# Down products of the expert layers, four units behind the up products in place of three

**Trace summary.** The page is one execution under the profiler, slowest core; times in us unless marked ns, Lnnn a source line. Parts: engine busy times, 40 slices in busy tenths (PEclk is TensorE's granted clock), DMA queues, the critical chain, the costliest instruction groups (busy, mean ns, idle before and its releaser), DMA issues.

```text
span 566.7 us, 20953 instructions
## 1 busy us (share of the span) xinstructions
PE 480.7 (85%) x7918; PEld 388.0 (68%) x7918; DVE 443.3 (78%) x1005; ACT 381.6 (67%) x707; POOL 310.6 (55%) x360
## 2 busy tenths in 40 slices
PE   0579799976997799888898997789889999999994
PEld 0468689865886366666666666466559798889983
DVE  6789797644788858989898988968349685679997
ACT  4788487754675166667777775667667676678884
POOL 7777477733576154575757242446623740677772
PEclk9999899999999579999999998999989999999998
DMA  8997767636888102131313645131125555863332
GB/s 261 322 331 213 216 124 165 154 108 154 169 142 193 33 22 90 46 101 35 98 40 96 192 131 164 54 101 41 40 66 122 161 134 130 153 166 101 84 85 62
DMA packets 125951, 72.28 MB, mean 128 GB/s; under 512 B 51872, under 2 KB 118688, under 8 KB 125856
## 3 DMA queue, kind: packets, MB, share of 16 engines
q1 hardware_dynamic: 118944, 56.78, 38.3%
q0 software_dynamic: 6912, 14.17, 10.0%
HBM read 18.88 MB, written 34.87 MB: 95 GB/s over the span
## 4 chain that ended last, share of the span: by engine, by line
PE 44%; DVE 25%; issue 11%; DMA 6%; POOL 6%; ACT 6%; SPq 1%; DVEq 0%; POOLq 0%; ACTq 0%
DVE negmax L1461 10%; PE bank L1685 7%; PE bank L1686 7%; PE bank L1687 7%; DVE pt L1320 4%; PE bank L1941 4%; PE bank L1822 3%; PE bank L1824 3%; PE bank L1830 3%; POOL yg L738 3%; DVE X L1337 3%; DMA pt<-sorted_x 3%; PE bank L2003 2%; ACT pt L1074 2%; PE bank L1971 2%
## 5 line engine op out<-in xcount | busy, mean ns | idle before, releaser
L738 POOL DMA_INDIRECT yg<-sorted_y,row x108 | 113.3, 1049 | 110.5 <-PE bank L1980 40.2
L1074 ACT ACTIVATE pt<-bank 128x768 f32<-128x768 f32 x128 | 103.7, 810 | 72.2 <-PE bank L1980 69.1
L1461 DVE TENSOR_REDUCE negmax<-bank 128x6 f32<-128x768 f32 x128 | 121.9, 955 | 27.3 <-PE bank L1958 25.6
L724 POOL DMA_INDIRECT sorted_x<-xs,row x108 | 113.2, 1048 | 51.6 <-issue 21.7
L1328 DVE SCALAR_TENSOR_TENSOR pt<-bank,pt 128x512 f32<-128x512 f32 x122 | 84.2, 690 | 57.9 <-PE bank L1687 44.3
L939 ACT ACTIVATE pt<-bank 128x512 f32<-128x512 f32 x122 | 72.8, 597 | 34.8 <-PE bank L1687 33.2
L1320 DVE TENSOR_TENSOR pt<-pt 128x512 f16<-128x512 f32 x122 | 83.3, 683 | 0.1
L945 ACT ACTIVATE pt<-pt 128x512 f16<-128x512 f32 x122 | 76.1, 624 | 1.1 <-DVE pt L1328 1.1
L1941 PE MATMUL bank<-zc 63*64 63x128 f16 (+1 forms) x1024 | 48.4, 266 | 29.8 <-DVE negmax L1461 26.8
L1822 PE MATMUL bank<-w2h,pt 128*128 (+1 forms) x488 | 69.8, 220 | 2.2 <-issue 1.8
L1824 PE MATMUL bank<-w2l,pt 128*128 (+1 forms) x488 | 69.1, 220 | 0.0
(11 more groups left out here) (184 smaller groups left out, 1297.7 us busy)
## 6 DMA issues: line engine op xcount, KB each, us to landing
sorted_y<-yb SPq DMA_DIRECT2D x82, 128.0 KB
sorted_x<-zeros SPq DMA_DIRECT2D x2, 2944.0 KB, 14.0
zc<-qk_rows SPq DMA_DIRECT2D x72, 64.0 KB
qk_rows<-qksplit SPq DMA_DIRECT2D x16, 256.0 KB, 3.3
sorted_x<-zeros SPq DMA_DIRECT2D x1, 2432.0 KB, 12.6
sorted_x<-zeros SPq DMA_DIRECT2D x1, 2176.0 KB, 9.6
X<-x_in SPq DMA_DIRECT2D x8, 256.0 KB, 5.3
zc<-w_up SPq DMA_DIRECT2D x8, 256.0 KB, 5.4
```

The costliest lines, as they stand in the source:

```text
L724: ps.indirect_dma_start(out=sorted_x[s], out_offset=bass.IndirectOffsetOnAxis(ap=row[:, s, k, t:t + 1], axis=0), in_=xs[:, R0[s] + t, :], ...
L738: ps.indirect_dma_start(out=yg[:, a % D_YG, k, :], out_offset=None, in_=sorted_y[s], in_offset=bass.IndirectOffsetOnAxis(ap=row[:, s, k, t ...
L1074: s_.activation(pt[:, hg, (u % 2) * 768:(u % 2 + 1) * 768].rearrange("p (a n) -> p a n", a=2), bank[:, B_ST:B_ST + 2, 0:384], ACT.Exp, sca ...
L1461: v_.tensor_reduce(negmax[:, q % 2, k], bank[:, b0:b0 + 2, 0:384].rearrange("p a (s k) -> p a s k", k=P), AX.X, ALU.max, negate=True).then ...
```

**Old kernel.**

| what | us |
|---|---|
| median of 3 runs | 569.88 |
| the profiled execution: its own time | 568.5 |
| its span in the trace | 566.7 |
| busy in the span: TensorE, VectorE, ScalarE, GpSimd | 480.7, 443.3, 381.6, 310.6 |
| 66 to 101 us (first layer, set 0): TensorE, VectorE busy of 35 | 34.36, 29.95 |
| 118 to 150 us (first layer, set 1): of 32 | 22.77, 13.85 |
| 150 to 168 us (first layer, set 1): of 18 | 17.93, 15.64 |
| 420 to 440 us (second layer begins): of 20 | 19.77, 17.22 |
| 440 to 505 us (second layer, routed tiles): of 65 | 62.66, 45.48 |
| 517 to 545 us (last dense units): of 28 | 27.78, 27.23 |

**Task.**

```python
def reference(x, WQ, WK, WV, WO, gate_w, w1, w2, w3):
    def ffn(x):                                   # 8 experts of hidden width 256, top 2 of 8
        flat = x.reshape(-1, 128)
        probs = softmax(flat @ gate_w.T)
        weights, idx = top_k(probs, 2)
        weights = weights / weights.sum(-1, keepdims=True)
        combine = sum(one_hot(idx, 8) * weights[..., None], axis=1)
        h1 = einsum('nd,ehd->neh', flat, w1)      # up products
        h3 = einsum('nd,ehd->neh', flat, w3)
        y = einsum('neh,edh->ned', silu(h1) * h3, w2)   # down products
        return einsum('ned,ne->nd', y, combine)
    x = x + 0.5 * ffn(layernorm(x))
    x = x + attention(layernorm(x))               # causal, 16 heads of 8
    x = x + 0.5 * ffn(layernorm(x))
    return x
```

**Patch.** LAG becomes 4: one more unit of up products, product and low part is made ahead at both starts, and each down product stands behind the up products four units later. BESIDE keeps 3, so that the work put between the units stays where it was relative to the down products. One of the nine additions before attention moves in among the first row maxima. The hidden parts have four buffers (`D_HID`), the banks of the up products two, as before.

```diff
--- before.py
+++ after.py
@@ -42,7 +42,7 @@
 TILES = 4
 GTOK = TILES * P
 CHUNKS = E * HID // P
-LAG = 3
+LAG, BESIDE = 4, 3
 HG = 4
 PAIRS = 8
 HALF = 64
@@ -384,7 +384,7 @@
             p = 1 if k >= T_DENSE[1] else 0
             return U_DENSE[p] + E * (k - T_DENSE[p]) + E - 1
-        EARLY = 9
+        EARLY = 8
         ADD_STEPS = RT[1] // 2
         GATHERS = ([(0, t, k) for t in range(RT[0]) for k in range(2)],
                    [(s, t, k) for s in (2, 3) for t in range(RT[s]) for k in range(2)])
@@ -392,10 +392,10 @@
         def gather_unit(p, d):
             return U_TILE[3] + 2 + 9 * d // 13 if p else U_TILE[1] + 2 + 7 * d // 10
-        ADDED = tuple(U_TILE[1] + n for n in (5, 7, 8, 9, 11, 15, 16, 18, 19))
+        ADDED = tuple(U_TILE[1] + n for n in (5, 7, 8, 9, 11, 15, 16, 18))
         assert len(ADDED) == EARLY and ADDED[-1] + LAG < U_SECOND
         assert gather_unit(0, len(GATHERS[0]) - 1) < U_SECOND
-        assert gather_unit(1, len(GATHERS[1]) - 1) + LAG < U_END
+        assert gather_unit(1, len(GATHERS[1]) - 1) + BESIDE < U_END
         def add_units(b):
@@ -578,16 +578,16 @@
                     store(*tile)
             def first_groups(k):
-                if k == NT[0] - 1:
+                if k == NT[0]:
                     for which in range(2):
                         keep_products(0, 0, which)
-                if k == NT[0] + 1:
+                if k == NT[0] + 2:
                     sp.wait_ge(zc_set, 64)
-                if NT[0] + 1 <= k < NT[0] + 4:
-                    n = 2 * (k - NT[0] - 1)
+                if NT[0] + 2 <= k < NT[0] + 5:
+                    n = 2 * (k - NT[0] - 2)
                     for side, r in (divmod(n, 3), divmod(n + 1, 3)):
                         stack_whole(0, 0, side, [r])
-                if k == Y_SECOND - LAG - 1:
+                if k == Y_SECOND - BESIDE:
                     for which in range(2):
                         keep_products(1, 1, which)
@@ -975,7 +975,7 @@
                     if i + LAG == NT[s] - 1 and s == 3:
                         block_copy(1, 0)
                     if beside:
-                        beside(i + LAG)
+                        beside(i + BESIDE)
             def dense(p, end, beside=None):
                 act.wait_ge(comb_done, p + 1)
@@ -1421,6 +1421,8 @@
             product(2)
             low_part(1)
             rows_low(0, 7)
+            product(3)
+            low_part(2)
             def second_set(n):
                 if n == 1:
@@ -1560,7 +1562,7 @@
             def paced_adds(unit):
                 for d, (s, t, k) in enumerate(GATHERS[1]):
-                    if k == 1 and unit == gather_unit(1, d) + LAG:
+                    if k == 1 and unit == gather_unit(1, d) + BESIDE:
                         add(s, t)
             def normalise(n, t):
@@ -1570,7 +1572,7 @@
                                  ALU.subtract, ALU.mult).then_inc(xn_dense, 1)
             def first_groups(unit):
-                slot = unit + LAG - U_TILE[0]
+                slot = unit + BESIDE - U_TILE[0]
                 if slot == 4:
                     dve.wait_ge(y_added, done(Y_DENSE[1] - 1, D_Y))
                 if slot in (4, 5):
@@ -1588,7 +1590,7 @@
                     q_low(0, 0)
                 if slot == 17:
                     k_low(0, 0)
-                slot = unit + LAG - U_TILE[1]
+                slot = unit + BESIDE - U_TILE[1]
                 if unit in ADDED:
                     add(0, ADDED.index(unit))
                 for t, moment in enumerate((9, 11, 13, 13)):
@@ -1632,9 +1634,11 @@
             low_part(U_SECOND + 1)
             dve.wait_ge(m1_freed, M1_TAIL + 3)
             statistics(1, GROUPS - 1, GROUPS % 2)
+            product(U_SECOND + 3)
+            low_part(U_SECOND + 2)
             def last_group(unit):
-                slot = unit + LAG - U_SECOND
+                slot = unit + BESIDE - U_SECOND
                 if slot == 3:
                     places(3)
                 if slot == 4:
@@ -1894,6 +1898,7 @@
             dense_up(0, 0, 1)
             gate_first(5)
             dense_up(0, 0, 2)
+            dense_up(0, 0, 3)
             def first_columns(n):
                 if n in (0, 2):
@@ -2136,6 +2141,7 @@
             tile_up(2, 1)
             o_project(M1_TAIL + 2)
             tile_up(2, 2)
+            tile_up(2, 3)
             def last_group(slot):
                 if slot == 3:
```

**Forecast.** TensorE was taken to set the pace over most of the expert stages. From 569.88 us, 1.0 gained and 0.4 lost gave 569.3 us, range 566.9 to 571.3; chances: faster 0.35, within 0.2% 0.42, slower 0.23.

**Effect.** The kernel now needs 1.5% more time.

The changed kernel takes 579.92 us (median of 10 runs, 572.83 to 582.44) against 569.61 us for the kernel before (10 runs, 565.06 to 573.52). The ratio is 1.0153, with a 95% interval from 1.0103 to 1.0202: slower by some 8.7 us, on the other side of the forecast and outside its range. The ratio leaves out the runs that lie over 1.5% above the fastest of the same kernel (two of the ten of the changed kernel), so it is smaller than that of the two medians, 1.0181. The profiled execution took 582.18 us, near the upper end of its runs.

A forecast was written before the change was run, and what follows sets the result against it.

The forecast's parts named there:

- It can return waiting time alone.: Expert stages: no matmul or VectorE pass is removed, so only TensorE's 3.0 us of waiting for low parts could be returned.
- The loads come as before; one down more, 0.67 us, after each wait.: Loaded tiles: TensorE's 9.4 us of waits stay, and one more down product, 0.67 us, is left after each.
- The gain of about 1 us.: Three bursts, about 0.68 us each, give at most about 2 us; VectorE nearly full in last dense layer, so about 1.
- The hand-over to attention at a net 0.4 us.: Before attention: normalisation and gathers start some 1.3 us later, one row maximum of about 0.9 us moves ahead; net cost 0.4.
- The slower case at 571.9 us.: Later gathers not hidden at hand-over (1.3 us), load-bound stretch gives one down back (0.7 us), nothing returned: about 571.9 us.

**Why the prediction was wrong.**

The main cause is not the deeper lag but what kept its place. The change puts the up products one unit further ahead, and keeps routing, the last low weights, normalisation, gathers and additions where they stood against the down products, so all of them come one unit later against the up products. With all of that in the first layer moved back by a unit (and the ninth addition ahead of attention again), and up products still four ahead in both layers, the kernel was as fast as before: ratio 1.0009 (0.9983 to 1.0035), against 1.0153 for the change as made.

- **"It can return waiting time alone."** This step failed. It counted instructions and found none added, and didn't ask which inputs the earlier up products read. The seventh unit of the first layer needs the last low parts of the weights, which VectorE makes beside the second down product. Asked for one unit earlier, they weren't there: TensorE stood 3.42 us (46.5 to 49.9 us) where it had stood 0.41, and its granted clock was half from 48.9 to 55.8 us. Of that stretch 5.8 us were work, and half the pace costs about half of them, 2.9 us. The third down product was 0.8 us late before the wait (45.69 us, 44.87 before); with 3.0 us more of waiting and the 2.9 this gives 6.7 us, and VectorE's next step of routing was 6.6 us late (58.90 us, 52.28 before). With only these weights made a unit earlier the wait was 1.39 us, no such stretch followed, and attention began 0.7 us late in place of 7.1. In runs that step went from 1.0153 to 1.0103, with intervals of about half a per cent either way, so the traces show where the time is lost and the runs can't size it. The reverse is clear of the noise: with three units as before and only these weights made a unit later, TensorE waited 2.48 us and the ratio was 1.0065 (1.0034 to 1.0095). In the trace of the changed kernel the low weights follow the fifth unit's low part and the addition behind it, at 47.95 us, 1.4 us after TensorE began to wait. The Trainium skill says that VectorE's queue is strictly first in, first out (PSUM — Partial Sum Buffer, "Engine vs sequencer instructions"); the trace agrees. On the clock, 256-column matmuls stood 0.21 us apart in the stretch and 0.11 outside it. The Trainium skill (TensorE: Matmul & The Clock Gate, "Wait — 56ns, not 53.3ns?") gives columns over 1.2 GHz at the lower level, and over 2.4 GHz plus 2.5 ns at the higher, by estimate 0.213 and 0.109 us; the trace agrees.

- **"The loads come as before; one down more, 0.67 us, after each wait."** Wrong in its first half; the second half no run here isolates. The first load of the second set waits for 32 scatters that GpSimd issues behind the routing, one after the other, over 44.0 us from the first start to the last. Routing 7.0 us late (rows known at 77.50 us, not 70.54) made the last scatter 6.6 us late (121.95 us, 115.41 before). TensorE began the set's first tile at 127.01 us in place of 120.58, and the first row maximum of attention was 7.1 us late. TensorE's wait for that tile grew from 2.77 to 5.93 us, but that isn't the loss: it was 5.79 us, too, with the scatters at their old time, since the up products four ahead ask for the tile earlier (TensorE stood from 114.6 us, not from 117.8).

- **The gain of about 1 us.** The mechanism was right and the gain had nowhere to go. TensorE's waits for low parts fell from 3.0 to 0.6 us. With the routing of the first dense layer back in place the up products ran up to 2.3 us ahead of the kernel before, and TensorE then waited 5.8 us for the first tile of the second set, since the scatters came at their old time. In the second layer the drain is longer: from the last low part to the end took 8.9 to 10.3 us in the traces with four units behind there, 6.6 with three.

- **The hand-over to attention at a net 0.4 us.** The mechanism was right, and one term was mis-sized: the landing of the last gather, kept at its 4.03 us. It was forecast that downs one unit later would delay the gathers by 1.3 us and that a row maximum moved ahead would return 0.9. With the first dense layer's routing put right but the rest as changed, the last gather was indeed issued 1.3 us later (181.36 us, 180.06 before) and four row maxima behind it in place of five returned 0.95 us; but the gather took 5.88 us to land, 1.85 more. The sum is 2.2 us, by which the ninth row maximum was late, though the first was 0.3 us early. The other three traces with these gathers left one unit late lost 1.7 to 2.6 us between the same two row maxima; the two with the whole first layer moved back lost none. In the runs, moving back what is left of the first layer (normalisation, gathers, additions, the splitting of queries and keys) was the largest single step, from 1.0078 to 1.0009, or 3.9 us. The traces don't account for that: they show some 2 us at the start of attention, of which two of the four had given 1.8 or more back by the 33rd row maximum. Which of the things moved together returns the 3.9 us isn't shown.

- **The slower case at 571.9 us.** It was added up from 1.3 us for the gathers and 0.7 for a down product, with nothing returned, and missed the low weights, the half clock and the scatters behind them, which are most of the loss in the trace.

What stays open: how the loss splits between the low weights and the rest. In the traces about 6.4 us are lost before attention begins and about 2 at its start; in the runs 0.5% goes with the weights, 0.25% with the other routing of the first dense layer and 0.7% with the rest of the first layer, each with an interval as large as itself or larger but the last. Their sum, and that no loss that can be measured remains with all of it moved, is shown.

**What to carry to other kernels.**

When one stage of a software pipeline is moved further ahead, everything else in the program order keeps its place against one of the two stages and changes it against the other: for each side job list who reads its result, and move it with that reader. Check the inputs that are made once (weights, tables, routing) as well as those of every unit. And before a gain is counted, ask what the engine that gets ahead meets next; here it was a chain of 32 scatters that ended at its old time, and the lead went into waiting for it.

**What the runs showed of the hardware.**

- In a wait of 3.42 us TensorE's granted clock fell to 0.50, the lower of its levels (1.2 GHz), and stayed there for 6.8 us (48.9 to 55.8 us of the changed kernel), though TensorE was busy for all of 50.0 to 55.7 us. So an idle time on TensorE can cost nearly twice, here 3.4 us of waiting and some 2.9 of slow work. How much follows isn't fixed by the wait: one of 3.31 us, in both kernels, was followed by 3.4 us of it before the change and 6.8 us after; one of 2.0 us, at the same place of attention in all eight traces, by 3.4 us in two of them and by none in six. Waits of 1.39 and 2.48 us, in two other runs, were followed by none.
- The last gather before attention landed in 4.03 us in the kernel before, where it was issued 0.3 us ahead of six transfers of queries and keys, and in 4.9 to 5.9 us in the four traces in which it was issued 1.3 to 1.5 us behind the first of them. That these transfers are the reason isn't shown.
